# Direct rows moved by units of eight rows over all 16 channels, instead of by pieces of sixteen rows

## The edit

Direct rows move in units of 8 rows per quarter. One DMA takes one quarter q of all 16 channels (16 partitions, 128 KB), four of them make a unit. Before, a load took 16 rows of one quarter of all channels (256 KB, four to a piece), and a store took 16 rows of all four quarters of one channel (4 partitions, 64 KB, sixteen to a piece). The buffers keep their size and are counted as four slots of a unit instead of two of a piece, each with a semaphore of its own, so that PE, ACT and SyncE wait by units. GpSimd issues two strips ahead of each unit, where four strips went ahead of each piece.

```diff
+SLOTS_IN = 4
+ALL_DIRECT = BLOCKS * (UNITS // SLOTS_IN) * PIECE_DMAS
...
+        def unit_rows(t, at_block, k, rr):
+            r, s = at_block
+            return t[:, bass.ds(r * B + (rr * M_BLOCK + k * M_UNIT), M_UNIT), bass.ds(s * B, B)]
+
+        def unit_slot(t, base, k, rr):
+            lo = unit_cols(k)
+            return t[base + rr:base + H:Q, lo:lo + UNIT].rearrange("p (m s) -> p m s", s=B)
+
+        def load_rows(eng, at_block, k, rr):
+            eng.dma_start(unit_slot(mixed_flat, LOWER, k, rr), unit_rows(x, at_block, k, rr)).then_inc(direct_loaded[k % SLOTS_IN], 16)
...
-                for kk in range(PIECES // 2 if last else PIECES):
-                    sp.wait_ge(mixed, piece_mixed[kk])
+                for k in range(UNITS - SLOTS_IN if last else UNITS):
+                    sp.wait_ge(mixed, unit_mixed[k])
                     for rr in range(Q):
-                        if kk < PIECES // 2:
-                            load_rows(sp, here, kk + 2, rr)
+                        if k + SLOTS_IN < UNITS:
+                            load_rows(sp, here, k + SLOTS_IN, rr)
                         else:
-                            load_rows(sp, following, kk - 2, rr)
+                            load_rows(sp, following, k + SLOTS_IN - UNITS, rr)
...
-            def store_piece(at_block, kk):
-                r, s = at_block
-                for c in range(C):
-                    rows = out[c, bass.ds(r * B, B), bass.ds(s * B, B)].rearrange("(q m) s -> q m s", q=Q)[:, kk * 2 * M_UNIT:(kk + 1) * 2 * M_UNIT, :]
-                    slot = result[UPPER + c * Q:UPPER + (c + 1) * Q, (kk % 2) * PIECE:(kk % 2 + 1) * PIECE]
-                    pool.dma_start(rows, slot.rearrange("p (m s) -> p m s", s=B)).then_inc(direct_stored[kk % 2], 16)
+            def store_unit(at_block, k):
+                for rr in range(Q):
+                    pool.dma_start(unit_rows(out, at_block, k, rr), unit_slot(result, UPPER, k, rr)).then_inc(direct_stored[k % SLOTS_IN], 16)
...
-                for kk in range(PIECES):
-                    pool.wait_ge(taken, p * UNITS + (2 * kk + 2 + FREE))
-                    store_piece(here, kk)
+                for k in range(UNITS):
+                    pool.wait_ge(taken, p * UNITS + (k + 1 + FREE))
+                    store_unit(here, k)
...
-                for kk in range(PIECES):
+                for k in range(UNITS):
                     if not first:
-                        store_channels(behind, 1 - par, range(4 * kk, 4 * kk + 4))
-                    pool.wait_ge(evacuated, p * UNITS + (2 * kk + 2 + FREE))
-                    store_piece(here, kk)
+                        store_channels(behind, 1 - par, range(2 * k, 2 * k + 2))
+                    pool.wait_ge(evacuated, p * UNITS + (k + 1 + FREE))
+                    store_unit(here, k)
...
+                    wait_if(act, direct_stored[k % SLOTS_IN], p * (2 * PIECE_DMAS) + (k // SLOTS_IN) * PIECE_DMAS)
                     if k % 2 == 0:
-
-                        wait_if(act, direct_stored[(k // 2) % 2], (p * 2 + k // 4) * PIECE_STORES)
                         wait_if(act, taken, p * UNITS + k)
...
                 for k in range(UNITS):
-                    if k % 2 == 0:
-                        pe.wait_ge(direct_loaded[(k // 2) % 2], p * (2 * PIECE_DMAS) + (k // 4 + 1) * PIECE_DMAS)
+                    pe.wait_ge(direct_loaded[k % SLOTS_IN], p * (2 * PIECE_DMAS) + (k // SLOTS_IN + 1) * PIECE_DMAS)
                     pe.wait_ge(turned_ready, p * UNITS + (k + 1))
```

More of the change, by code:

```diff
@@ L54 @@
 PIECE_DMAS = Q * 16
-PIECE_STORES = C * 16
-ALL_DIRECT = BLOCKS * PIECES // 2 * PIECE_STORES
+SLOTS_IN = 4
+ALL_DIRECT = BLOCKS * (UNITS // SLOTS_IN) * PIECE_DMAS
 STRIP_DMAS = C * 16
@@ L198, in program @@
         turned_loaded = [sem(f"turned_loaded{k}") for k in range(2)]
-        direct_loaded = [sem(f"direct_loaded{k}") for k in range(2)]
+        direct_loaded = [sem(f"direct_loaded{k}") for k in range(SLOTS_IN)]
         turned_ready, mixed, evacuated, taken = sem("turned_ready"), sem("mixed"), sem("evacuated"), sem("taken")
         bias_ready, diag_masked = sem("bias_ready"), sem("diag_masked")
-        direct_stored = [sem(f"direct_stored{k}") for k in range(2)]
+        direct_stored = [sem(f"direct_stored{k}") for k in range(SLOTS_IN)]
         turned_stored = [sem(f"turned_stored{k}") for k in range(2)]
@@ L254, in wait_if @@
                 eng.wait_ge(semaphore, value)
-        def load_rows(eng, at_block, kk, rr):
-            eng.dma_start(piece_side(mixed_flat, LOWER, kk, rr),
-                          direct_dram(x, at_block, kk, rr)).then_inc(direct_loaded[kk % 2], 16)
+        def unit_rows(t, at_block, k, rr):
[6 more added lines that the diff above has]
+            eng.dma_start(unit_slot(mixed_flat, LOWER, k, rr), unit_rows(x, at_block, k, rr)).then_inc(direct_loaded[k % SLOTS_IN], 16)
         def load_strips(eng, at_block, par, cs):
@@ L299, in _ @@
             sp.wait_ge(sums_kept, ROUNDS)
-            for kk in range(2):
+            for k in range(SLOTS_IN):
                 for rr in range(Q):
-                    load_rows(sp, first, kk, rr)
+                    load_rows(sp, first, k, rr)
             sp.wait_ge(tables_summed, 1)
@@ L309, in block_rows @@
                 following = None if last else place(sp, p + 1, next_diag)
-                piece_mixed = [p * UNITS + (2 * kk + 2) for kk in range(PIECES)]
+                unit_mixed = [p * UNITS + (k + 1) for k in range(UNITS)]
                 if not isinstance(p, int):
-                    piece_mixed = [sp.snap(sp.to_reg(n)) for n in piece_mixed]
-                for kk in range(PIECES // 2 if last else PIECES):
-                    sp.wait_ge(mixed, piece_mixed[kk])
+                    unit_mixed = [sp.snap(sp.to_reg(n)) for n in unit_mixed]
+                for k in range(UNITS - SLOTS_IN if last else UNITS):
+                    sp.wait_ge(mixed, unit_mixed[k])
                     for rr in range(Q):
-                        if kk < PIECES // 2:
-                            load_rows(sp, here, kk + 2, rr)
+                        if k + SLOTS_IN < UNITS:
+                            load_rows(sp, here, k + SLOTS_IN, rr)
                         else:
-                            load_rows(sp, following, kk - 2, rr)
+                            load_rows(sp, following, k + SLOTS_IN - UNITS, rr)
             with sp.Fori(0, PAIR_BLOCKS // 2 - 1) as i:
@@ L373, in _ @@
                 diagonal_block_stores(i * 2 + 1)
-            for slot in range(2):
+            for slot in range(SLOTS_IN):
                 pool.wait_ge(direct_stored[slot], ALL_DIRECT)
-                pool.wait_ge(turned_stored[slot], PAIR_BLOCKS // 2 * STRIP_DMAS)
+            for par in range(2):
+                pool.wait_ge(turned_stored[par], PAIR_BLOCKS // 2 * STRIP_DMAS)
         @block.scalar
```

## The computation

```python
def reference(x, weights, bias):
    g = group_norm(x)                      # 8 groups of 2 channels, over the whole image
    Y = sum(basis_apply(g, weights[i], blocks) for i, blocks in enumerate(PARTITIONS))
    return x + Y + sum(bias)
```

## The kernel as it stood

| what | value |
|---|---|
| median of three executions | 2966.89 us (2959.13 to 2970.05) |
| the profiled execution's own time | 2944.65 us |
| its span | 2943.0 us |
| DVE busy over the span | 2398.3 us, 81% |
| PE busy (matmul) | 1977.9 us, 67% |
| POOL busy (issues of stores) | 1699.0 us, 58% |
| ACT busy | 1287.0 us, 44% |
| DMA, mean over the span | 286 GB/s |
| stores of direct rows | 2304 of 64 KB |
| stores of strips | 448 of 256 KB |
| loads of direct rows | 576 of 256 KB |

### Its profile

How to read it: one execution, slowest core, us unless ns; L and a number is a source line. 1 busy time by engine, 2 the same in 40 slices (tenths; PEclk the granted TensorE clock), 3 DMA queues, 4 the chain that set the end, 5 groups by cost and what they waited for, 6 DMA issues and landing times.

```text
span 2943.0 us, 31570 instructions
## 1 busy us (share of the span) xinstructions
PE 1977.9 (67%) x5594; PEld 686.1 (23%) x5594; DVE 2398.3 (81%) x2102; ACT 1287.0 (44%) x2840; POOL 1699.0 (58%) x2756
## 2 busy tenths in 40 slices
PE   5666666665767667666676676666766776777775
PEld 0000000012322222222232222222222222222222
DVE  7777777768898999998998999999999997555553
ACT  5566566652443333434344334333433343444443
POOL 0000000002687777877777787877877788666777
PEclk7666666667888888887887887888887888888888
DMA  9999999997799999999999999999999999999997
GB/s 404 421 421 421 421 422 422 421 354 147 208 277 259 279 269 243 271 266 266 265 279 250 265 270 273 275 277 263 269 266 274 259 296 267 221 221 216 219 205 125
DMA packets 571652, 842.34 MB, mean 286 GB/s; under 512 B 178190, under 2 KB 473102, under 8 KB 538766
## 3 DMA queue, kind: packets, MB, share of 16 engines
q1 hardware_dynamic: 202384, 428.17, 43.8%
q0 software_dynamic: 220160, 270.38, 36.3%
q10 hardware_dynamic: 148990, 142.68, 16.3%
HBM read 570.75 MB, written 268.44 MB: 285 GB/s over the span
## 4 chain that ended last, share of the span: by engine, by line
issue 48%; DMA 21%; ACT 11%; POOL 6%; ACTq 5%; POOLq 3%; PE 3%; DVE 1%; SPq 1%; DVEq 0%
DMA turned<-in_x 12%; DMA out<-result 7%; ACT mixed_in L404 6%; POOL out L340 5%; ACTq L262 4%; ACT result L456 4%; POOLq L340 3%; PE psum L542 2%; DMA mixed_in<-in_x 2%; POOL out L344 1%; SPq L257 1%; ACT mixed_in L399 1%; DVE mixed_in L634 0%; POOLq L344 0%; PE psum L548 0%
## 5 line engine op out<-in xcount | busy, mean ns | idle before, releaser
L340 POOL DMA_DIRECT2D out<-result x2304 | 1435.2, 623 | 1095.8 <-ACT result L456 782.7
L542 PE MATMUL psum<-mixed_in,mix 128*128 128x512 f32 x2304 | 1296.6, 715 | 698.7 <-ACT result L456 461.6
L456 ACT ACTIVATE result<-psum,per_row_now 128x256 f32<-128x256 f32 x2304 | 862.5, 502 | 1208.2 <-DMA out<-result 733.6
L634 DVE STREAM_TRANSPOSE mixed_in<-turned 64x2048 f32<-64x2048 f32 x288 | 1058.0, 3674 | 7.1
L733 DVE STREAM_TRANSPOSE turned<-result 64x2048 f32<-64x2048 f32 x224 | 824.3, 3680 | 117.4 <-ACT result L456 71.3
L542 PEld LDWEIGHTS psum<-mixed_in,mix 128*128 128x128 f32 x2304 | 514.5, 231 | 1361.5 <-issue 1238.2
L489 PE MATMUL psum<-turned,result 128*32 128x512 f32 x2048 | 424.2, 918 | 217.0 <-DMA turned<-in_x 217.0
L589 DVE BATCH_NORM_STATS2 result<-turned 128x6 f32<-128x512 f32 x640 | 394.6, 679 | 0.0
L344 POOL DMA_DIRECT2D out<-turned x448 | 263.7, 589 | 140.8 <-issue 120.2
L548 PE MATMUL psum<-along_now,spread 96*128 96x512 bf16 x1152 | 297.0, 379 | 7.3 <-ACT along_now L432 7.3
L399 ACT ACTIVATE mixed_in<-turned 128x2048 bf16<-128x2048 f32 x96 | 183.3, 1910 | 229.7 <-DMA turned<-in_x 229.7
(11 more groups left out here) (94 smaller groups left out, 111.8 us busy)
## 6 DMA issues: line engine op xcount, KB each, us to landing
turned<-in_x SPq DMA_DIRECT2D x256, 1024.0 KB, 14.3
mixed_in<-in_x SPq DMA_DIRECT2D x576, 256.0 KB, 9.7
out<-result POOLq DMA_DIRECT2D x2304, 64.0 KB, 6.7
turned<-in_x ACTq DMA_DIRECT2D x544, 256.0 KB, 10.5
out<-turned POOLq DMA_DIRECT2D x448, 256.0 KB, 7.5
turned<-in_x SPq DMA_DIRECT2D x32, 256.0 KB, 11.5
result<-in_weights ACTq DMA_DIRECT2D x31, 1.0 KB, 5.9
result<-in_consts SPq DMA_DIRECT2D x1, 290.5 KB, 5.3
```

The lines of the kernel that those rows point to most:

```text
L340: pool.dma_start(rows, slot.rearrange("p (m s) -> p m s", s=B)).then_inc(direct_stored[kk % 2], 16)
L456: one = nc.scalar.activation(result[:, lo:lo + B], banks[:, m, :], ACT.Identity, bias=per_row_now[:, par, k * M_UNIT + m:k * M_UNIT + m + 1])
L542: nc.tensor.matmul(banks[j], mix[:, :], mixed_flat[:, lo:lo + BANK], start=True, stop=False, skip_group_check=True)
L634: v.transpose(unit_side(mixed_flat, UPPER, k), unit_strips(UPPER, par, k)).then_inc(turned_ready, 1)
```

## On the chip

Faster: a run takes 5.5% less time than it did.

The changed kernel takes 2796.61 us, the median of four executions (2794.2 to 2811.37), against 2963.01 us (2958.65 to 2970.05) for the kernel before. The ratio is 0.9446, with a 95% interval from 0.9412 to 0.9479. The profiled execution of the changed kernel has a span of 2809.7 us, against 2943.0.

A forecast was written before the change was run, and what follows sets the result against it. The prediction took the direct-store loop to pace the diagonal and add gaps to DVE's pace in the pairs; savings of 62 and 64 us gave 2967 - 126 = 2841, taken as 2845 us, between 2775 and 2950.

The forecast's parts named there:

- the stores' loop: Direct stores in pairs and diagonal: issues and landing hold slots, ACT waits 413 of 1200 us; halved issues remove this.
- the sum: Whole kernel: 62 us saved in the pairs and 64 on the diagonal, 2967 - 126 = 2841 us, taken as 2845.
- The load side only gets finer waits.: Loads of direct rows: finer waits only, with no saving of their own counted.
- The pairs: Stage of strip stores and DVE transposes: 62.7 to 60.5 us a block at DVE's pace, 28 x 2.2 = 62 us saved.
- The diagonal: Diagonal blocks: 57 to about 49 us each, set by PE, ACT and transfers, 8 x 8 = 64 us saved.
- The cost of an issue: POOL's store issues: 256 KB costs no more than 64 KB (589 and 624 ns), so four per unit take 2.5 us.
- The DMA share as no wall: DMA engines 98% in use in the pairs: read as stretched transfers, since the diagonal shows 97% at 217 against 271 GB/s.
- Its direct stores run at 12 GB/s an engine: Diagonal direct stores: 24.52 MB in 37.7% of 16 x 330 us, offered as support that the DMA share is no wall.
- The strongest way to the other side: DMA share is a wall and twice as many half-size loads cost 2% efficiency: 3010 us; slower had chance 0.06.

## Afterwards

### Why the prediction was right, and where it was not

The forecast was 2845 us between 2775 and 2950, faster with 0.85; measured were 2796.6 us, a ratio of 0.9446 (0.9412 to 0.9479). That the stores' loop set the pace was right. That the loads added nothing was wrong, and the number came out in part by luck: the change included the loads, for which the sum had no term.

**The main cause** is the time GpSimd took to issue a piece's stores. A buffer of `result` in two slots is filled by ACT, stored, and can be filled again when the store has landed; sixteen issues of some 11 us stood in that loop. With the loads by units, sixteen issues to a piece took 1.011 times the kernel before, four issues of the same form 0.956. ACT's wait for the stores was 344 and 31 us in 1200. When the four issues were held back to 13.3 us by other work on GpSimd, the time rose to 1.084, a part of it by strip stores that were held back with them.

**It needs the loads as its other half, and this step of the prediction was wrong:** "The load side only gets finer waits." With the changed stores and the old loads by pieces the kernel took 3096.9 us, 1.055 times the kernel before; with the new loads and the old stores 0.990; with both 0.945. With the stores in their new form the direct loads come late. Changed stores with loads by pieces took their median from issue to landing from 9.8 to 14.4 us for the same 256 KB, PE waited 413 of 1200 us for them where it had waited 83, and the chain that ended last ran over them for 39% of the span. Quick issues are not needed for that: with sixteen issues of the new form the median was 12.2 us already and the time 1.033. Why the form delays the loads is open. Loads by units bring PE's wait down to 32 us. The profile before had a warning that the prediction passed over. PE already waited 83 us for direct loads, and a piece's slot on the load side has the same loop as one on the store side: issue, landing, and the mixing of two units before it is free. The prediction worked out only the stores' loop.

**The pairs: 60.5 us a block forecast, 60.8 us measured** (316 strip stores, sixteen to a block, in 1200 us), from 62.7. DVE went from 282 to 291 of 300 us, so its sixteen transposes of 3.68 us now set the pace. Over the whole stage 42 us came, where 62 were forecast. The count of strip stores flatters: from start to start of every eighth transpose back, the 26 blocks after the first take 62.9 us on average before and 61.3 after, and the first takes 75 and 76. So 1.6 us a block were gained, not 2.2. The path was right and this term too large.

**The diagonal: 49 us a block forecast, 47.3 us measured** (169 stores, 32 to a block, in 250 us), from 57. This term was too small: the diagonal and the end after it gave 91 us, not 64. At 9.7 us a block it is 78 us for eight blocks; the other 13 us were not traced. ACT's wait for direct stores went from 108 of 330 us to 3.7 of 250. DVE does half the work there, and PE is busy 82 of 100 us, it was 73. PE's own work got shorter as well, 40.5 us a block (2500 to 2750 us) against 43.5 (2550 to 2880 us), at a granted clock of 0.91 against 0.87 (one window of 100 us in each); the sum had no term for that.

The two misses have opposite signs. In the profiled executions they nearly cancel, 133 us against the 126 of the sum; the medians differ by 166.

**The cost of an issue** was read right from the groups by line: it hardly depends on the size. 64 KB took 624 ns, 128 KB now 530, 256 KB 564 to 589. The Trainium skill, "DMA: Bandwidth & Descriptors", section "Anatomy of one DMA — SWDGE (gpsimd) path", calls the generation of descriptors a small, variable part of a DMA's cost and places most of its fixed cost in completion. For a single DMA the first point fits these rows, 0.62 us of work on GpSimd against 7.0 us from issue to landing; how much of the 7.0 us is completion no run here shows. In a loop with sixteen of them one after another the issues were the larger part, 11 us against a landing of 7.

**The DMA share as no wall: right.** At the same 97 to 98%, 280 GB/s pass where 271 did in the pairs, and on the diagonal 255 at 95% where 217 did at 97%.

**"Its direct stores run at 12 GB/s an engine" as a sign of slack** was half an argument. The new form does move faster, 21.99 MB in 29.1% of 16 x 250 us, which is 18.9 GB/s an engine. But it was a loss by itself: with sixteen issues left as they were, the new form alone made the kernel 3.3% slower with loads by pieces, and 2.1% slower than the old form with loads by units (1.011 against 0.990).

**The strongest way to the other side** was named as "twice as many loads of half the size make transfers less efficient", which gave 3010 us. The opposite held: the loads by units are what makes the change work, though whether by their size or by the wait for one unit is open. The real danger on that side was late loads of pieces, and it had 3097 us.

### What to carry to other kernels

Where one ring of buffers brings data to a chain of engines and another takes it away, work out the loop of both before loosening one: for each slot the issues, the landing and the use of it, against the time in which the slot comes round. If the one that is not touched already shows waits, it can take over, and the kernel can get slower than it was. The time of issuing counts in such a loop, even on an engine that is not busy all the time; fewer and larger DMAs cut it (16 to 4 issues a piece took this kernel from 1.011 to 0.956). Whether finer slots of the stores help on top was not shown here. Test the two sides of such a change alone and together, because their effects do not add.

### What the runs showed of the hardware

- The form of a store can slow the loads beside it. Sixteen stores of 64 KB over 16 partitions and 16 channels took the place of sixteen stores of 64 KB over 4 partitions and one channel, and the direct loads, which were not changed, landed after 12.2 us instead of 9.8. Both forms carry their data in packets of 4096 bytes, 65536 of them in the whole kernel, so the size of the data packets is not the reason; the old form had 110592 packets of 16 bytes more. The packets of the loads, 1024 bytes as before, took 69 ns each instead of 62 (queue of the direct loads, 1200 to 2400 us). Why is open. The Trainium skill, "DMA: Bandwidth & Descriptors", section "Latency and other measured facts", reports low rates for copies between HBM tensors whose rows lie 4 or 8 MiB apart. The new form writes to 16 channels 16 MB apart at once; no run here tests whether the two have to do with each other.
- On GpSimd's queue the time of one issue did not grow with its bytes: 513 ns for 64 KB over 16 partitions, 530 ns for 128 KB, 564 ns for 256 KB, and 624 ns for 64 KB over 4 partitions.
- One row of 1024 float32 cleared by GpSimd took 944 ns.
